# Attention over 64 tokens rebuilt: whole tiles of twelve heads, two-part inputs from the stage before, and VectorE's older tile first

### Which function is being tuned?

```python
h = tok_ref(x, ...)                       # patches, MLP, attention in windows, MLP
h = h + attn_ref(layernorm(h), ...)       # cosine attention
h = h + ffn_ref(layernorm(h), ...)        # router, attention, MLP, low-rank choice

# tok_ref, with WIN = 64 tokens, NH = 12 heads, D = 192, dh = 16
def sparse_attn(y):
    nW = N // WIN
    qkv = (y @ qkv_w + qkv_b).reshape(B, nW, WIN, 3, NH, dh)
    q, k, v = (qkv[:, :, :, 0], qkv[:, :, :, 1], qkv[:, :, :, 2])
    scores = jnp.einsum('bwqhd,bwkhd->bwhqk', q, k) * dh ** (-0.5)
    a = jax.nn.softmax(scores, axis=-1)
    o = jnp.einsum('bwhqk,bwkhd->bwqhd', a, v).reshape(B, N, D)
    return o @ proj_w + proj_b

# ffn_ref, over the same 64 tokens and 12 heads
xa = _ln(x, ln1_g, ln1_b)
q = (xa @ wq.T + bq).reshape(B, N, HEADS, HD).transpose(0, 2, 1, 3)   # k, v alike
s = jax.nn.softmax(jnp.einsum('bhqd,bhkd->bhqk', q, k) / np.float32(np.sqrt(HD)), axis=-1)
o = jnp.einsum('bhqk,bhkd->bhqd', s, v).transpose(0, 2, 1, 3).reshape(B, N, DIM)
o = o @ wo.T + bo
h = x + bits[:, :, 0:1] * o
```

### What does the change do?

- "tok" and "ffn" get a function of their own; "cos" keeps the old one without its branches.
- The unit is a tile of 128 tokens and all twelve heads. Heads lie in three groups of 32 rows (two heads each); scores are 12 products of 32 rows by 128 columns per tile, into a tile of three PSUM banks that has one copy. Maximum, difference, exponential, sum and weighting work on 768 elements per partition for 384 before, half as often.
- The stage before (patches, router) writes the input already as high and low summand, packed on 128 partitions. Queries and keys take 3 times 5 products per part in place of 24, the values 2 times 5 fp32r products in place of 16 fp32 ones; biases come in with ScalarE's copy, or are folded into the projection's bias.
- The products that fold the biases move from the end of the MLP stage to the end of the patch stage; the gains are folded and split in the MLP stage.
- VectorE takes output, sum and reciprocal of older tiles first in its turn, then maximum and difference of the newer one, then half of the value copies. ScalarE does the other half. The loops of the two stages are written out.

```diff
+def split_weights(dve, raw, high, low, steps):
+    dve.tensor_copy(high[:, :, :], raw[:, :, :]).then_inc(steps, 1)
+    wait(dve, steps, 1)
+    return dve.tensor_tensor(low[:, :, :], raw[:, :, :], high[:, :, :].bitcast(F32), ALU.subtract)
+
+
+def scale_and_split(dve, raw, gain, high, low, steps, n):
+
+    for c in range(2):
+        dve.tensor_scalar(high[:, c, :], raw[:, c, :], gain[:, c:c + 1], None, ALU.mult).then_inc(steps, 1)
+    wait(dve, steps, n + 2)
+    for c in range(2):
+        last = dve.scalar_tensor_tensor(low[:, c, :], raw[:, c, :], gain[:, c:c + 1], high[:, c, :].bitcast(F32),
+                                        ALU.mult, ALU.subtract)
+    return last
...
+def packed_rows(pe, out, x, cols, high, low, outs):
+
+    pairs = ((x[:, 0, cols], high[:, 0, outs]), (x[:, 0, cols], low[:, 0, outs]), (x[:, 2, cols], high[:, 1, outs]),
+             (x[:, 2, cols], low[:, 1, outs]), (x[:, 1, cols], high[:, 0, outs]))
     for n, (a, b) in enumerate(pairs):
         last = pe.matmul(out, a, b, start=(n == 0), stop=(n == len(pairs) - 1))
     return last
@@ -301,7 +307,8 @@
...
-        yT = mem.sb("yT", [HALF, 2, GROUP])
+        yT = mem.sb("yT", [P, 3, GROUP], F32R)
+        proj_rows = mem.sb("proj_rows", [1, 2, DIM])
...
-                sp.wait_ge(y_stored, 32)
-                for j in range(2):
-                    sp.dma_start(w["part_xT"][0:HALF, j, :, :], y_dram[j]).then_inc(w["tok_x_loaded"][j], 16)
+                for n, name in enumerate(("tok_proj", "ffn_proj")):
+                    sp.wait_ge(rows_set, n + 1)
+                    sp.dma_start(w[name][HALF:HALF + 1, 1, :], proj_rows[:, n, :]).then_inc(rows_placed, 16)
+                sp.wait_ge(y_stored, 64)
+                for j in range(XRING):
+                    sp.dma_start(w["part_xs"][:, j, :, :].bitcast(F32), y_dram[j]).then_inc(w["tok_x_loaded"][j], 16)
+                sp.wait_ge(rows_placed, 32)
                 sp.wait_ge(x1_stored, 16 * GROUPS)
...
+                def fold_columns():
+                    for which in ("tok", "ffn"):
+                        pe.wait_ge(w["done"][which], w["counts"][which])
+                    pe.wait_ge(evacuated, TILES * GROUPS)
+                    jobs = [(R_IN_COL, "r_in", "r_ln", 0, P), *((QK_COL + c, "ffn_qkv", "ln1", c * P, P) for c in range(3)),
+                            *((FC1_COL + k, "fc1", "ln2", k * P, P) for k in range(KM)),
+                            *((V_COL + c, "ffn_qkv", "ln1", 2 * DIM + c * HALF, HALF) for c in range(2))]
+                    for at, name, norm, c0, rows in jobs:
+                        last = layer(pe, ps_patch[0][0:rows, at:at + 1],
+                                     [w[name + "_raw"][0:feature_rows(c), c, c0:c0 + rows] for c in range(2)],
+                                     [w[norm + "_b"][0:feature_rows(c), c:c + 1] for c in range(2)])
+                    last.then_inc(cols_mm, 1)
+                    layer(pe, ps_patch[1][0:1, 0:DIM], [w["tok_v_b"][:, c:c + 1] for c in range(2)],
+                          [w["tok_proj"][0:HALF, c, :] for c in range(2)]).then_inc(rows_mm, 1)
+
+                def fold_row():
+                    pe.wait_ge(cols_set, 2)
+                    pe.wait_ge(rows_set, 1)
+                    layer(pe, ps_patch[1][0:1, 0:DIM], [w["ffn_shift"][0:HALF, V_COL + c:V_COL + c + 1] for c in range(2)],
+                          [w["ffn_proj"][0:HALF, c, :] for c in range(2)]).then_inc(rows_mm, 1)
...
-                            wait(pe, y_ready, 2 * (i - 1))
-                            keep_warm(pe, idle, ps_h[0], 14)
+                            fold_columns()
...
-                            act.activation(yT[:, c, :], ps_h[c][0:HALF, :], ACT.Identity,
-                                           bias=w["ff2_col"][:, c:c + 1]).then_inc(y_ready, 1)
+                            rows, at = (slice(0, P), 0) if c == 0 else (slice(REST, P), 2)
+                            act.activation(yT[rows, at, :], ps_h[c][rows, :], ACT.Identity,
+                                           bias=w["ff2_col"][rows, c:c + 1]).then_inc(y_high, 1)
                         wait(act, y_ready, 2 * i)
                         for a in range(2):
-                            act.dma_start(y_dram[2 * (i - 1) + a], yT[:, :, span(a, PART)]).then_inc(y_stored, 16)
...
-                        split_weights(dve, w, "ff1", weight_step).then_inc(weight_split, 1)
+                        split_weights(dve, w["ff1"], w["ff1_high"], w["ff1_low"], weight_step).then_inc(weight_split, 1)
+                    if isinstance(i, int) and i == GROUPS:
+                        dve.wait_ge(w["done"]["tok"], w["counts"]["tok"])
+                        split_weights(dve, w["tok_qkv_raw"], w["tok_qkv_high"], w["tok_qkv_low"], tok_step).then_inc(tok_split, 1)
+                        fold_biases()
+                    if active(1):
+                        for c in range(2):
+                            wait(dve, y_high, 2 * (i - 1) + c + 1)
+                            if c == 0:
+                                dve.scalar_tensor_tensor(yT[:, 1, :], ps_h[0][:, :], w["ff2_col"][:, 0:1], yT[:, 0, :].bitcast(F32),
+                                                         ALU.add, ALU.subtract).then_inc(y_ready, 1)
+                            else:
+                                dve.scalar_tensor_tensor(yT[0:REST, 2, :], ps_h[1][REST:P, :], w["ff2_col"][REST:P, 1:2],
+                                                         yT[REST:P, 2, :].bitcast(F32), ALU.add, ALU.subtract).then_inc(y_ready, 1)
 
                 sweep_pairs(dve, GROUPS, 1, turn)
...
+def window_phase(nc, w, kind, x_dram, res_dram, out_dram, first_group):
+    high, low = w[f"{kind}_qkv_high"], w[f"{kind}_qkv_low"]
+    proj_w = w[f"{kind}_proj"]
+    qk_bias = w["tok_qk_b"] if kind == "tok" else w["ffn_shift"][:, QK_COL:QK_COL + 3]
     row = ROW if kind == "ffn" else DIM
-    score_scale = 1.0 if cos else float(HD) ** -0.5
-    Q0, K0, V0 = 0, DIM, 2 * DIM
+    score_scale = float(HD) ** -0.5
+    L_S, L_SUM, L_T, L_PV, L_OUT, L_V = 3, 4, 5, 6, 7, 3
+    TURNS = NT + L_OUT + 1
+    KEYS = ((0, HALF, 0, 0), (0, HALF, 1, 1), *((1 if n else 0, 32 * n, 2, n - 1 if n else 2) for n in range(4)))
+    KLOADS = 2 * len(KEYS)
 
     with ExitStack() as ctx:
         mem = Memory(nc, ctx, kind)
+        x = w["part_xs"]
+        qk = mem.sb("qk", [P, 2, 3, PART])
+        kmask = mem.sb("kmask", [HALF, 2, 2, 2, PART])
+        vblk = mem.sb("vblk", [P, 2, 2, 2, HH, 2 * HD])
+        rowmax = mem.sb("rowmax", [P, PAIRS, 4])
+        shifted = mem.sb("shifted", [P, 2, PAIRS, 4, SEQ])
+        probs = mem.sb("probs", [P, 3, PAIRS, 4, SEQ])
+        total = mem.sb("total", [P, HEADS])
+        rtotal = mem.sb("rtotal", [P, 2, HEADS])
+        probsT = mem.sb("probsT", [P, 2, 2, PAIRS, P])
+        oT = mem.sb("oT", [HALF + 1, 2, 2, P])
+        res = mem.sb("res", [P, 2, 2, row])
+        outb = mem.sb("outb", [P, 2, 2, DIM])
+        ps_s = mem.ps("ps_s", (P, PAIRS, 512))
+        ps_t = [mem.ps(f"ps_t{c}") for c in range(2)]
+        ps_x = mem.ps("ps_x")
+        ps_o = mem.ps("ps_o")
+        ps_r = mem.ps("ps_r")
+        x_loaded = w[f"{kind}_x_loaded"]
...
+        def tile(i, lag):
+            n = i - lag
+            return n if 0 <= n < NT else None
+        def part_of(i, lag):
+            j, r = divmod(i - lag, 2)
+            return j if r == 0 and 0 <= j < PARTS else None
+        def v_piece(engine_op, a, hh, slot):
+            source = ps_x[span(a, SEQ), 0:2 * DIM].rearrange("p (t b h d) -> p t b h d", t=2, h=2, d=HD)[:, :, :, hh, :]
+            return engine_op(vblk[span(hh, SEQ), slot, :, a, :, span(hh, HD)], source)
+        with nc.Block() as block:
+            @block.sync
+            def _(sp):
+                def load_res(j):
+                    sp.dma_start(res[:, j % 2, :, :], res_dram[j]).then_inc(res_loaded[j % 2], 16)
+                def load_keys(j, entries):
+                    for c, row0, chunk, b in entries:
+                        for hh in range(2):
+                            rows = slice(32 * b + HD * hh, 32 * b + HD * (hh + 1))
+                            source = slice(row0 + HD * hh, row0 + HD * (hh + 1))
+                            sp.dma_start(kmask[rows, j % 2, c, hh, :], qk[source, j % 2, chunk, :]).then_inc(kmask_loaded[j % 2], 16)
+                for j in range(2):
+                    load_res(j)
+                for i in range(TURNS):
+                    j = part_of(i, L_OUT + 1)
+                    if j is not None:
+                        wait(sp, out_ready, 2 * (j + 1))
+                        sp.dma_start(out_dram[j], outb[:, j % 2, :, :]).then_inc(stored[j % 2], 16)
+                        if j + 2 < PARTS:
+                            load_res(j + 2)
+                    j = part_of(i, 0)
+                    if j is not None:
+                        wait(sp, qk01_ready, 2 * (j + 1))
+                        wait(sp, scored, 2 * (j - 1))
```

(255 more changed lines are left out.)

511 lines of the change are left out of this document (166 added, 345 removed).

### What did one profiled run look like?

How to read it: one execution, slowest core, us unless ns; L and a number is a source line. 1 busy time by engine, 2 the same in 40 slices (tenths; PEclk the granted TensorE clock), 3 DMA queues, 4 the chain that set the end, 5 groups by cost and what they waited for, 6 DMA issues and landing times. The chain is left out here.

```text
span 1313.2 us, 29313 instructions
## 1 busy us (share of the span) xinstructions
PE 1235.2 (94%) x9952; PEld 944.7 (72%) x9952; DVE 784.6 (60%) x2065; ACT 558.8 (43%) x1089; POOL 323.0 (25%) x455
## 2 busy tenths in 40 slices
PE   6999997899999899996999997997999998999998
PEld 6999996566666699873555555654666665898997
DVE  3322321788888354444989986665888885455442
ACT  0332332344444444433666665652544443423232
POOL 2221220222222111113444443112222222101001
PEclk8999999999999899997999998998999999999999
DMA  9533211122222111101111112542122222213221
GB/s 245 177 103 114 73 48 36 37 62 61 66 58 56 49 49 48 48 25 32 33 34 36 36 25 78 166 146 50 45 66 67 57 64 56 74 50 86 61 73 39
DMA packets 109104, 89.53 MB, mean 68 GB/s; under 512 B 23465, under 2 KB 103853, under 8 KB 108016
## 3 DMA queue, kind: packets, MB, share of 16 engines
q1 hardware_dynamic: 105712, 85.56, 23.6%
q10 hardware_dynamic: 3328, 3.15, 0.8%
HBM read 47.64 MB, written 28.44 MB: 58 GB/s over the span
## 5 line engine op out<-in xcount | busy, mean ns | idle before, releaser
L940 POOL TENSOR_TENSOR tok_probs<-tok_probs,tok_rtotal 128x384 f32<-128x384 f32 x64 | 53.9, 843 | 148.6 <-DVE tok_rtotal L997 148.6
L940 POOL TENSOR_TENSOR ffn_probs<-ffn_probs,ffn_rtotal 128x384 f32<-128x384 f32 x64 | 54.0, 844 | 147.4 <-DVE ffn_rtotal L997 147.4
L497 DVE TENSOR_TENSOR patch_xr<-patch_ps_patch,weights_patch_b 128x192 f32<-128x192 f32 x32 | 11.4, 357 | 110.6 <-PE patch_ps_patch L208 98.5
L208 PE MATMUL patch_ps_patch<-weights_patch_w,patch_raw 128*128 128x192 f32 x384 | 67.2, 333 | 10.3 <-DMA patch_raw<-in_patches 9.1
L940 POOL TENSOR_TENSOR cos_probs<-cos_probs,cos_rtotal 128x384 f32<-128x384 f32 x64 | 53.4, 834 | 80.4 <-DVE cos_rtotal L997 79.8
L208 PEld LDWEIGHTS patch_ps_patch<-weights_patch_w,patch_raw 128*128 128x128 f32 x384 | 63.6, 194 | 11.6 <-DMA patch_raw<-in_patches 6.6
L208 PE MATMUL last_ps_f<-weights_fc,last_hT 128*128 128x192 f32 x384 | 67.0, 328 | 0.8 <-ACT last_hT L1696 0.8
L208 PEld LDWEIGHTS last_ps_f<-weights_fc,last_hT 128*128 128x128 f32 x384 | 62.2, 190 | 2.6 <-ACT last_hT L1696 1.7
L208 PE MATMUL mlp_ps_f<-weights_ff,mlp_hT 128*128 128x192 f32 x384 | 63.9, 327 | 0.0
L420 PE MATMUL patch_ps_y<-weights_ff,patch_hT 128*128 128x192 f32 x384 | 63.7, 326 | 0.0
L420 PEld LDWEIGHTS patch_ps_y<-weights_ff,patch_hT 128*128 128x128 f32 x384 | 62.8, 190 | 0.7
(11 more groups left out here) (274 smaller groups left out, 3101.0 us busy)
## 6 DMA issues: line engine op xcount, KB each, us to landing
patch_raw<-in_patches SPq DMA_DIRECT2D x8, 1536.0 KB, 7.1
ffn_res<-scratch_zb SPq DMA_DIRECT2D x16, 200.0 KB, 2.6
scratch_x<-patch_x SPq DMA_DIRECT2D x8, 384.0 KB, 3.0
scratch_y<-patch_yT ACTq DMA_DIRECT2D x16, 192.0 KB, 2.7
weights_part_xT<-scratch_y SPq DMA_DIRECT2D x16, 192.0 KB, 2.4
tok_res<-scratch_x SPq DMA_DIRECT2D x16, 192.0 KB, 2.5
tok_kmask<-tok_qkT SPq DMA_DIRECT2D x96, 32.0 KB, 2.0
scratch_x<-tok_outb SPq DMA_DIRECT2D x16, 192.0 KB, 2.0
```

What stands on the lines that cost most here:

```text
L208: last = pe.matmul(out, a, b, start=(n == 0), stop=(n == len(lhs) - 1))
L497: dve.tensor_tensor(xr[:, t, :], ps_patch[t % 2][:, 0:DIM], w["patch_b"][:, :], ALU.add).then_inc(evacuated, 1)
L940: pool.tensor_tensor(probs[:, ring, :, :], probs[:, ring, :, :], rtotal[:, ring % 2, :].unsqueeze(2).to_broadcast([P, HH, SEQ]), ALU.mult) ...
```

### What were the times without the change?

| | |
|---|---|
| time, median of 3 | 1319.36 us (1319.25 to 1322.31) |
| profiled execution, own time | 1315.64 us |
| span of its trace | 1313.2 us |
| TensorE busy | 1235.2 us (94%) |
| VectorE busy | 784.6 us (60%) |
| ScalarE busy | 558.8 us (43%) |
| GpSimd busy | 323.0 us (25%) |
| mean granted TensorE clock | 0.969 |

### Faster or slower?

Change in run time: +2.9%.

The changed kernel takes 1358.77 us (median of four executions, 1353.89 to 1361.79) for 1319.51 us of the kernel before on the same chip: a ratio of 1.0289, 95% interval 1.0254 to 1.0324. It is slower. The profiled execution took 1357.21 us, its trace spans 1355.4 us, and the mean granted TensorE clock is 0.899, for 0.969 before.

A forecast was written before the change was run, and what follows sets the result against it. TensorE at 4.7 us a tile, with the ScalarE-VectorE loop just below, was taken to bound attention at 9.8 us a part. 1319 - 76 - 2 = 1241 us, raised to 1245 us in case row groups do not overlap; range 1212 to 1285.

The forecast's parts named there:

- TensorE's work per part falls from 12.55 to about 9.45 us: Attention stages over 64 tokens: scores save 1.7 us, query and key products 1.1, values 0.3, leaving about 9.45 us a part.
- the forecast 0.8: Attention scores on TensorE: about 0.8 us a tile if the three row groups run side by side.
- The way to "slower" that was named: Attention: row groups one after another, single score buffer in series, 6.6 us a tile, about 1335 us; slower given 0.06.
- ScalarE and VectorE's loop over one score buffer takes 4.4 to 4.6 us a tile and sets 9.8 us a part: Attention: exponential, sum, maximum and difference loop, 4.4 to 4.6 us a tile, just below TensorE's 4.7; 9.8 us a part taken.
- The estimate of 0.95 us for operations of 768 elements: VectorE in attention: 0.95 us per 768-element operation, estimated from 354 ns for 192 elements and 553 to 558 for 384.
- The gain is 2.75 us times 16 parts in each stage, less 6 us for fill and drain, 76 us for both: Both attention stages over 64 tokens: 44 us a stage, less 6 us for longer fill and drain, 76 us in all.
- Elsewhere little moves, -2 us: Other stages: moved bias products and a dropped round trip gain a few us, extra patch-stage splits cost about as much.

### Why was the prediction wrong?

The forecast was 1245 us, 5.6% faster; measured was 1358.77 us, 2.9% slower (ratio 1.0289), outside the range of 1212 to 1285 us.

**The main cause.** In both attention stages over 64 tokens the keys are spread by DMA, now by twelve copies per part of 256 tokens where six did it before. Eight of them can only be issued after the last query-key product, and SyncE takes 0.61 us for each. In the part measured most closely, from its first issue (310.22 us) to the scores (316.47 us) 6.25 us pass: 4.94 us of issue and 1.3 us of landing. TensorE has only about 4 us of other work in that time, so it stands 2.2 us, and up to 4.1 us in other parts: 101 us of such waits in both stages, where there were 0.2 us before. Behind most of these waits the granted clock is 0.50, here for about 6.7 us. This part takes 13.64 us where one took 12.55. With three of the eight copies issued by ScalarE and nothing else changed the kernel took 1244.70 us, 114 us less (110 us when the 4 us between the two chips are taken off), and 5.4% less than the kernel before on the same chip; with half of the copies left out 1222.04 us.

**The clock.** Close to half of this cost is not the wait but what follows it. TensorE ran at full clock up to the wait, stood 2.2 us, and came back at 1.2 GHz. With nine unused products in the wait the mean clock from 270 to 340 us rose from 0.76 to 1.00 and the kernel fell to 1307.61 us, 51 us less, with the same copies. The Trainium skill, "TensorE: Matmul & The Clock Gate", section "What's actually happening", says that half rate is the default and activity releases it; the run with filled waits agrees with that. It is the clock that turned a gain into a loss: where it stayed at 1.00 behind such a wait, as in 5 of 30 parts of the changed kernel, a part took 10.7 to 11.1 us, still less than the 12.55 us before, and with the waits filled the kernel was no slower than before (1307.61 for 1315.65 us on that chip, one execution).

Point by point:

- *TensorE's work per part falls from 12.55 to about 9.45 us.* The direction is right, the size too careful: at full clock it is busy 8.35 us a part. The three row groups of the scores run side by side: 0.61 us a tile in place of the forecast 0.8 and the former 1.6 us. With half of the key copies left out a part took 8.46 to 8.89 us in all. The way to "slower" that was named, row groups one after another at 6.6 us a tile, did not come about (by the prediction's own terms it would have given 1338 to 1350 us, not 1335 us); the kernel got slower by another way.
- *ScalarE and VectorE's loop over one score buffer takes 4.4 to 4.6 us a tile and sets 9.8 us a part.* Close, and somewhat high: with half of the key copies left out 4.2 to 4.45 us a tile were run, and 8.46 to 8.89 us a part. The estimate of 0.95 us for operations of 768 elements held (930 ns maximum, 958 ns difference, 953 ns sum). It was not the limit of the measured kernel: with VectorE's older order put back a part took 13.63 us for 13.64 at the low clock and 10.73 us for 10.76 at the full one.
- *The gain is 2.75 us times 16 parts in each stage, less 6 us for fill and drain, 76 us for both.* This is the step that failed. The 9.8 us a part behind it are the larger of two engines' work; the chain from the last query-key product over SyncE's issue of the key copies to the next scores, 6.25 us that TensorE's 4 us of other work cannot hide, stood in it at nothing and without a reason, and so did the clock that falls behind the wait. A part took 13.0 and 12.6 us on average in the two stages for the forecast 9.8. In place of -76 us the two stages gave +23.6 us (229.7 for 216.1 and 229.1 for 219.1). Where the issue is shared they take 173.6 and 177.5 us, which is -84 us: for a kernel with that chain shortened the sum was near.
- *Elsewhere little moves, -2 us.* Wrong by about 21 us. The patch stage ends 11.4 us later, the router takes 10.0 us more; MLP, cosine attention and last MLP gain 2.8 us together. In the patch stage the bias products have one column each, but each still loads 128 by 128 weights; they and the folded row take from 201.24 to 212.73 us, where idle products had taken 3.7 us:

```profile
201.24 0.59 PE L211 MATMUL patch_ps_patch<-weights_r_ln_b,weights_r_in_raw 128*128 128x1 f32 x4
...
203.63 6.18 PE L211 MATMUL patch_ps_patch<-weights_ln_b,weights_fc_raw 128*128 128x1 f32 x24
...
211.36 1.44 PE L211 MATMUL patch_ps_patch<-front_tok_proj,front_tok_v_b 96*1 96x192 f32 x4
212.73 0.80 PE L244 MATMUL patch_ps_h<-patch_xT,weights_ff_high 128*128 128x512 f32 x1
```

  TensorE counts as busy throughout, yet the granted clock falls, and the MLP's first products run at half clock too (windows: us, then busy time of PE, PEld, DVE, ACT and POOL, granted clock, DMA share, GB/s):

```profile
201.20:212.70 11.50, 11.50 (x54) 10.14 (x52) 5.24 (x8) 1.94 (x4) 0.00 (x0) 0.61 0.20 70
212.70:217.40 4.70, 4.70 (x12) 3.71 (x12) 0.35 (x1) 0.69 (x1) 0.00 (x0) 0.50 0.00 0
```

  Before, in the same place:

```profile
201.78 3.36 PE L216 MATMUL patch_ps_h<-patch_idle 128*128 128x128 f32 x28 [0.57 <-ACT patch_yT L455]
205.51 0.47 PE L247 MATMUL patch_ps_h<-patch_xT,weights_ff_high 128*128 128x512 f32 x1 [0.36 <-issue]
```

  With eleven of the twelve columns left out the next stage began 6.7 us earlier than in the changed kernel and 2.8 us earlier than in the earliest of five others with the same patch stage. From the MLP's first product to the next stage it took 26.8 us even so, for 22.0 us before, so part of the 11.4 us has another cause, which stays open. In the router VectorE makes the low half of the next stage's input (twice 0.69 us per group) ahead of the sum that frees TensorE's bank, and TensorE's wait for that sum rose from 3.4 to 9.9 us (before, then after, below). That is 6.5 of the router's 10.0 us at most; it is read from the traces and was not tried by itself:

```profile
PE router_ps_a L208 <- DVE router_h L1488: 3.4, 3, 1.9
...
PE router_ps_a L211 <- DVE router_h L1656: 9.9, 7, 2.5
```

That the total came out near the forecast once the issue was shared (1244.70 for 1245 us) is luck in part, as errors cancel: the stages of attention gained 84 us for the forecast 76 us, the others still lost where nothing was expected, and the chip of that run was about 4 us faster.

### What carries over to other kernels?

Where a wait needs several DMAs, count the issues behind the last thing they wait for, times what one issue takes in the trace (0.61 us here), add one landing, and hold this against the work that the waiting engine has in the meantime; bytes per copy say nothing of it. The Trainium skill, "DMA: Bandwidth & Descriptors", section "Rules for kernel authors", says of issuing from several engines that "it only saves sequencer issue time"; here that alone was worth about 110 us, with a DMA share of 0.23 to 0.31 in the two stages. A short wait of TensorE in every turn of a loop can cost more than its length, when the granted clock falls behind it (here 2.2 us of wait and about 3.35 us of clock), so look at the clock in windows of a microsecond before believing the length of the wait.

### What did the runs show of the hardware?

- TensorE idle for 2.2 us came back at a granted clock of 0.50 for about 6.7 us (wait ended at 302.83 us), and in the same kernel after waits of 2.24 and 2.42 us (ended at 371.58 and 382.35 us) the clock stayed at 1.00 for the whole part of 10.8 us. With the issue shared, waits of 0.5 to 1.0 us in parts of 8.9 to 9.9 us (270 to 380 us) left it at 1.00.
- TensorE busy with one-column products throughout 201.2 to 212.7 us had a granted clock of 0.61 on average, and 0.50 in the 4.7 us after.
- A key copy of 16 rows by 1 KB (16 KB) holds SyncE's queue for 0.61 us, and one of twice the bytes little longer: six copies of 32 KB took 4.00 us before (0.67 us each), eight of 16 KB 4.94 us after; on ScalarE's queue three took 2.13 us.
- The time of one kernel goes with its mean granted clock from execution to execution: with VectorE's older order 1334.11 us at 0.921, and 1359.39 to 1365.00 us at 0.890 to 0.893.
- 24 passes of 32 rows, 64 weights and 128 columns took 0.61 us at full clock, as against 1.60 us for the eight passes of 128 rows by 384 columns that gave the same scores (the trace shows 128 rows in those products, not 96).
